# Another order of the pieces on every engine within a pass of a pipelined macaron block

## The chip, the cores and the metric

One Trainium2 chip, one of its cores. The core has four compute engines that run their own instruction streams and meet only at semaphores: PE (TensorE, matrix products), DVE (VectorE), ACT (ScalarE) and POOL (GpSimd); SP (SyncE) issues the transfers. The metric is the device time of one execution in microseconds.

## The reference, cut to what matters

The input is x of shape 8 x 512 x 128 in float32. Three blocks are added to it in turn.

```python
x = x + 0.5 * ffn(layernorm(x))      # block a
x = x + attention(layernorm(x))      # blocks b and c
x = x + 0.5 * ffn(layernorm(x))      # block e, the same weights
```

`ffn` is a mixture of 8 experts with one chosen per token. A gate product gives 8 logits; the highest wins; a running count over all 4,096 tokens drops tokens beyond the 512 places of an expert; the kept token is multiplied with its expert's 128 x 128 matrix and scaled by its probability. `attention` has 16 heads of width 8. Each query sees a window of 64 keys around it, and in a second softmax every 64th key of the sequence; both results are added and go through an output projection.

```python
logits = einsum('bnqhd,bnkhd->bhnqk', qb, kn) * scale   # blocks of 64 queries
attn_local = softmax(where(valid, logits, NEG))
attn_g = softmax(einsum('bnhd,bghd->bhng', q, kg) * scale)
out = (attn_local @ vn + attn_g @ vg) @ w_out + b_out
```

## The kernel before

A sequence of 512 tokens is one unit of work, in four tiles of 128 tokens. The program is a software pipeline of 14 rounds (-2 to 11), also called passes here. In a round each stage works on another sequence: `x` loads, `p` is the first layernorm, `g` the gate of both feed-forward blocks, `a` the first feed-forward block, `b` projections and maxima of the attention, `c` its weighing and output, `d` the third layernorm, `e` the second feed-forward block, `f` the store. The lags are in `LAG`. Stages `p`, `a`, `b`, `c` and `e` are all in rounds 3 to 6; round 7 lacks only `p`.

What each engine does in a round is written out by hand in its own `body(r)`: a list of calls under `if a:`, `if b:` and so on. An engine executes its list strictly in that order, so a piece whose input is late holds everything behind it on that engine.

PE writes six places in PSUM: bank `T`, banks `Y0` and `Y1`, bank `O`, and the double banks `S0` and `S1`. The table `USES` gives, for each bank, the order of its uses in a round; `e_exp0` is expert tile 0 of stage `e`. A use may start only when the one before it in the table has been read out. `PLACES`, `filled`, `emptied` and `claim` turn that table into semaphore values, so the order of `body` on PE and the order in `USES` have to match.

The path through a round, by the names of the pieces:

- `turn` (PE, line 547) transposes the normalised tokens into `T`; `evacuate` on ACT (line 849) copies them to `xt[0]` for `a`, `nt` for `b`, `xt[1]` for `e`.
- `q_k` (PE, line 610) projects. ACT copies out `qf`, `kf` (`fp32_qk`) and casts them (`higher_parts`, lines 904 and 906). `lower_parts` on DVE (lines 1178 to 1182) makes the remainders. SP (`stack`, lines 368 to 381) sends both through DRAM into the stacked layout `qx`, `ks`, which PE needs for `logits(r, "b", 0)`.
- `gate` (PE), `route`, `choose` and `keep` (DVE), `gate_exp` (ACT), `locations` and `gates_turned` (PE) make the gates; `bias` (PE, line 589) and `residual` (DVE, line 1128) start the sum of a feed-forward block, and then come the four `experts` tiles (PE, lines 601 to 603), each in two halves, `Y0` and `Y1`.
- For `a` DVE scales and adds the half in `Y0` (`combine`, lines 1142 to 1154), ACT scales the half in `Y1` (`scale_experts`, line 865), and POOL adds up (`combine`, lines 471 to 477). For `e` ACT scales both halves and POOL adds up (`combine_all`, lines 487 to 502), but for the last three sequences DVE takes one half (`combine_half`).
- `logits` (PE, line 665) with `"b"` feeds `block_max` on DVE (line 1216), eight blocks a round; with `"c"`, one round later, it feeds `exp` on ACT (line 880), then `weigh` (PE, line 684), `pair` (ACT, line 933), `weighed_turned` (PE, line 693), `normalise` and `add_global` (DVE, lines 1229 to 1238), `out_turned` (PE, line 707), ACT's copy `bt`, `project` (PE, line 713) and `attention_out` (DVE, line 1247).
- `statistics` and `layernorm` on DVE have `rsqrt` on POOL (line 459) between them. `add_bias` (POOL, line 465) adds the output bias to x1 for the round after.
- `second_buffers` (POOL, lines 449 and 450) fills the second set of buffers once, in round 0.

## Time and profile before

| | |
|---|---|
| median of 3 runs | 496.01 us (494.04 to 503.61) |
| profiled execution | 496.61 us |
| span, first to last instruction | 494.8 us |
| mean granted TensorE clock | 0.932 |
| busy: PE / DVE / ACT / POOL | 369.1 / 329.8 / 253.6 / 175.2 us |
| busy share: PE / DVE / ACT / POOL | 75 / 67 / 51 / 35% |
| chain that ended last: DVE / PE / ACT / issue / POOL | 36 / 33 / 18 / 10 / 2% |
| busy share of the 16 DMA engines | 25.1% |

Busy is the share of the span in which an engine had an instruction under way. The spans of matmuls overlap and their ends are modelled, so PE's share is not its load. The chain that ended last is followed back from the last instruction, at each step to what released it; "issue" is time in which an engine waited for nothing that the profile shows. The chain is spread over all the engines and over many lines, of which the largest has 9%.

### The profile page before, as it was taken

What the parts mean: (1) busy time and instruction counts of PE and PEld (TensorE: products, weight loads), DVE (VectorE), ACT (ScalarE), POOL (GpSimd) and SP (SyncE); (2) the same over time, 40 slices, a digit from 0 to 9 for tenths busy, and PEclk for the clock granted to TensorE, in tenths of its full rate; (3) what the DMA queues carried; (4) which work ended last, traced back from release to release, by engine and by line L of the source; (5) the groups of instructions that cost most, each with busy time, mean ns of one, the idle gap of its engine ahead of it and who ended that gap; (6) DMA issues with size and microseconds to landing.
All of it is one profiled execution on the core that took longest, in us unless ns stands there. A gap on an engine that the chain in (4) does not pass through costs nothing.

```text
span 494.8 us, 11599 instructions
## 1 busy us (share of the span) xinstructions
PE 369.1 (75%) x4387; PEld 245.0 (50%) x4387; DVE 329.8 (67%) x1001; ACT 253.6 (51%) x600; POOL 175.2 (35%) x255
## 2 busy tenths in 40 slices
PE   0645665987688878887889888888888876768664
PEld 0213333754475546554755465556555556555221
DVE  5672687479667876688557946884578554973553
ACT  0232323752484578457744676558635872265323
POOL 3353024022402573246403760277016720230325
PEclk9995788899799999999969998999899997999979
DMA  5600871370044005400450018000900063000000
GB/s 165 163 0 0 158 183 22 107 84 1 4 130 60 2 3 133 77 1 5 117 92 1 1 37 154 1 3 3 185 3 1 4 134 55 1 21 8 1 21 22
DMA packets 26723, 26.75 MB, mean 54 GB/s; under 512 B 3884, under 2 KB 22380, under 8 KB 26668
## 3 DMA queue, kind: packets, MB, share of 16 engines
q1 hardware_dynamic: 26668, 26.01, 25.1%
q8 instruction: 35, 0.57, 0.5%
q14 instruction: 20, 0.16, 0.1%
HBM read 17.09 MB, written 8.91 MB: 53 GB/s over the span
## 4 chain that ended last, share of the span: by engine, by line
DVE 36%; PE 33%; ACT 18%; issue 10%; POOL 2%; DVEq 0%; POOLq 0%; ACTq 0%
ACT scaled L865 9%; DVE rmax L1216 6%; PE bank_O L684 4%; PE bank_T L589 4%; PE bank_Y L610 3%; PE bank_Y L601 3%; ACT pr L880 3%; PE bank_S L665 3%; DVE acc L1145 3%; PE bank_Y L603 2%; PE bank_Y L602 2%; PE bank_T L547 2%; PE bank_T L693 2%; DVE acc L1128 2%; DVE xt_lo L1075 2%
## 5 line engine op out<-in xcount | busy, mean ns | idle before, releaser
L865 ACT ACTIVATE scaled<-bank_Y,gms 128x128 f32<-128x128 f32 x336 | 93.6, 375 | 99.9 <-PE bank_Y L603 99.8
L665 PE MATMUL bank_S<-qx,ks 114*128 114x128 f16 (+1 forms) x1024 | 83.0, 227 | 12.4 <-DVE rmax L1216 9.4
L665 PEld LDWEIGHTS bank_S<-qx,ks 114*128 114x128 f16 (+1 forms) x1024 | 68.2, 102 | 27.5 <-DVE rmax L1216 11.8
L1216 DVE TRANSPOSE_TENSOR_REDUCE rmax<-bank_S 128x32 f32<-128x1024 f32 x64 | 77.7, 1233 | 0.0
L880 ACT ACTIVATE pr<-bank_S 128x1024 f32<-128x1024 f32 x64 | 65.4, 1023 | 17.1 <-PE bank_S L665 17.1
L601 PE MATMUL bank_Y<-we_hi,xt_lo 128*128 128x512 f16 x128 | 51.1, 399 | 18.1 <-DVE odd L1145 5.2
L471 POOL TENSOR_TENSOR twos<-scaled 128x256 f32<-128x256 f32 x32 | 23.3, 729 | 108.0 <-ACT scaled L865 108.0
L459 POOL TENSOR_TENSOR rstd<-ve,mhalf 128x4 f32<-128x4 f32 x24 | 24.5, 1021 | 101.8 <-DVE ve L1047 101.2
L684 PE MATMUL bank_O<-pr,va 128*9 128x64 f32 x2048 | 45.2, 232 | 16.5 <-ACT osb L933 9.6
L602 PE MATMUL bank_Y<-we_hi,xt_hi 128*128 128x512 f16 x128 | 50.9, 398 | 0.0
L603 PE MATMUL bank_Y<-we_lo,xt_hi 128*128 128x512 f16 x128 | 50.5, 394 | 0.0
L684 PEld LDWEIGHTS bank_O<-pr,va 128*9 128x9 f32 x2048 | 32.8, 96 | 32.7 <-issue 28.5
L547 PE MATMUL bank_T<-cst,xn 128*128 128x128 f32 x96 | 19.5, 331 | 27.7 <-DVE onesb L1033 10.1
L1178 DVE TENSOR_TENSOR q<-qf,q 128x512 f16<-128x512 f32 x8 | 5.5, 694 | 51.0 <-ACT q L904 51.0
L601 PEld LDWEIGHTS bank_Y<-we_hi,xt_lo 128*128 128x128 f16 x128 | 12.9, 100 | 45.7 <-issue 31.0
L1069 DVE TENSOR_SCALAR xn<-x,mv,rstd 128x128 f32<-128x128 f32 x96 | 32.5, 446 | 3.2 <-POOL rstd L459 3.2
L487 POOL TENSOR_TENSOR fours<-scaled 128x512 f32<-128x512 f32 x20 | 25.3, 1267 | 24.7 <-ACT scaled L865 18.5
L484 POOL TENSOR_TENSOR twos<-scaled 128x256 f32<-128x256 f32 x12 | 8.7, 724 | 64.6 <-ACT scaled L865 64.6
L1128 DVE TENSOR_TENSOR acc<-bank_T,x 128x512 f32<-128x512 f32 x16 | 11.1, 692 | 30.3 <-PE bank_T L589 30.3
L933 ACT ACTIVATE osb<-bank_O 128x512 f32<-128x512 f32 x32 | 19.0, 595 | 21.6 <-PE bank_T L693 21.5
L547 PEld LDWEIGHTS bank_T<-cst,xn 128*128 128x128 f32 x96 | 12.3, 160 | 32.9 <-DVE onesb L1033 10.1
L1145 DVE SCALAR_TENSOR_TENSOR acc<-bank_Y,gms,acc 128x128 f32<-128x128 f32 x64 | 22.1, 346 | 8.3 <-PE bank_Y L603 7.8
(118 smaller groups left out, 700.1 us busy)
## 6 DMA issues: line engine op xcount, KB each, us to landing
ks<-k_parts SPq DMA_DIRECT2D x16, 384.0 KB, 7.9
k_parts<-k SPq DMA_DIRECT2D x8, 432.0 KB, 2.8
q_parts<-q SPq DMA_DIRECT2D x8, 384.0 KB, 2.4
qx<-q_parts SPq DMA_DIRECT2D x16, 192.0 KB
ks<-in_k_rows SPq DMA_DIRECT2D x2, 1056.0 KB
qx<-in_q_rows SPq DMA_DIRECT2D x2, 1056.0 KB
x<-in_x SPq DMA_DIRECT2D x8, 256.0 KB, 4.2
out<-y SPq DMA_DIRECT2D x8, 256.0 KB, 7.7
```

The costliest lines, as they stand in the source:

```text
L487: nc.gpsimd.tensor_tensor(fours[:, :, :], scaled[1][:, t % 2, 0:4, :], scaled[1][:, t % 2, 4:8, :], ALU.add)\
L547: last = nc.tensor.transpose(T[:, t * P:(t + 1) * P], xn[f][:, t, :], ident)
L601: nc.tensor.matmul(out, lo, we_hi[:, cols], start=True, stop=False, skip_group_check=True)
L602: nc.tensor.matmul(out, hi, we_hi[:, cols], start=False, stop=False, skip_group_check=True)
L603: nc.tensor.matmul(out, hi, we_lo[:, cols], start=False, stop=True, skip_group_check=True).then_inc(full[f"Y{n}"], 1)
L665: last = nc.tensor.matmul(bank[s][:, c * P:(c + 1) * P], ks[pb][0:rows, c, n % 2, (n // 2) * P:(n // 2 + 1) * P], qx[pb][0:rows, c, :, n * ...
L684: last = nc.tensor.matmul(O[32 * c:32 * c + VW, j * P + (n % 2) * W:j * P + (n % 2 + 1) * W], va[pb][:, n, h, :], pr[n % 2][:, h, :], star ...
L865: last = nc.scalar.activation(scaled[f][:, t % 2, slot, :], bank[n][:, (e - first) * P:(e - first + 1) * P], ACT.Copy, scale=gms[:, t, f, ...
L880: nc.scalar.activation(pr[n % 2][:, :, :].rearrange("p h w -> p (h w)"), bank[s][:, :], ACT.Exp).then_inc(read[s], 1)
L1069: nc.vector.tensor_scalar(xn[f][:, t, :], src[:, t, :], mv[f][:, t, 0:1], rstd[f][:, t:t + 1], ALU.subtract, ALU.mult)\
L1145: ins = nc.vector.scalar_tensor_tensor(out=half[:, t, :], in0=src, scalar=gms[:, t, 0, e:e + 1], in1=half[:, t, :], op0=ALU.mult, op1=ALU.add)
L1216: nc.vector.tensor_reduce(rmax[:, n // 4, :, n % 4, :], bank[s][:, :].rearrange("p (h v q) -> p h v q", v=2, q=32), AX.X, ALU.max, apply_t ...
```

## The change

Each engine's `body(r)` lists its pieces in another order, and `USES` is rewritten to match. PE's order at the start of a round is now transposes of `a` and two blocks of logits first; out_turned 0 and the first expert tile of `a` come right behind the bias of `a`. DVE begins a round with `statistics_x`. POOL makes the second buffers ahead of `rsqrt` in round 0, adds the bias after `combine(r, 0)`, takes `combine_all` 0 of `e` ahead of `combine` 1, and `combine_all` 1 behind `combine` 3. ACT's list follows. Two waits are new: `add_bias` waits until the last output tile of the round before has been read, and `attention_out` of tile 0 waits for `x1b_ready`. `Round.whole` and PE's `warm` are defined and called by nobody. SP's list is the same.

```diff
-    "T": "e_xt b_nt a_xt g_gate b_lg g_loc g_gmt a_bias e_bias c_ot0 c_ot1 c_ot2 c_ot3 b_pgt b_vg".split(),
-    "Y0": "b_q b_v0 c_og0 a_exp0 c_wo0 c_og1 a_exp1 c_wo1 e_exp0 c_og2 a_exp2 c_wo2 e_exp1 c_og3 a_exp3 c_wo3 e_exp2 e_exp3".split(),
-    "Y1": "b_k b_v1 c_bt0 a_exp0 c_bt1 a_exp1 e_exp0 c_bt2 a_exp2 e_exp1 c_bt3 a_exp3 e_exp2 e_exp3".split(),
+    "T": "a_xt b_nt e_xt g_gate b_lg g_loc c_ot0 g_gmt a_bias e_bias c_ot1 c_ot2 c_ot3 b_pgt b_vg".split(),
+    "Y0": "b_q b_v0 c_og0 a_exp0 c_wo0 c_og1 a_exp1 e_exp0 c_og2 e_exp1 c_wo1 a_exp2 c_og3 a_exp3 c_wo2 c_wo3 e_exp2 e_exp3".split(),
...
     return self.seq(stage) % 2
 
+def whole(self):
+
+    return all(s in self.stages for s in "pabce")
+
 def halved(self, stage):
 
     return self.seq(stage) >= HALVED
...
 def add_bias(r):
 
     pb = r.buf("b")
+    if r.ran("b", 2):
+        pool.wait_ge(read["Y0"], r.emptied("Y0", "c_wo3", 1))
     pool.wait_ge(sems["x1_ready"], r.nth("x1_ready", TILES, "b"))
     nc.gpsimd.tensor_tensor(x1b[pb][:, :, :], x1[pb][:, :, :], bout_s[:, :].unsqueeze(1).broadcast_to([P, TILES, P]), ALU.add)\
         .then_inc(sems["x1b_ready"], 1)
...
 def body(r):
     p, a, b, d, e = (s in r.stages for s in "pabde")
-    if b:
-        add_bias(r)
+    if r.i == 0:
+        second_buffers()
     if p:
         rsqrt(r, 0, "p")
-    if r.i == 0:
-        second_buffers()
     if a:
         combine(r, 0)
-        combine(r, 1)
+    if b:
+        add_bias(r)
     if e:
         combine_all(r, "e", 0)
     if a:
+        combine(r, 1)
         combine(r, 2)
+        combine(r, 3)
     if e:
         combine_all(r, "e", 1)
     if a:
-        combine(r, 3)
+        rsqrt(r, 1, "a")
     if d:
         rsqrt(r, 2, "d")
     if a:
...
+
+def warm(r, n, use, full_rounds, other_rounds):
+
+    k = full_rounds if r.whole() else other_rounds
+    if k:
+        pe.wait_ge(read[n], PLACES[n][use, r.i] + 1)
+    for _ in range(k):
+        nc.tensor.matmul(bank[n][:, 0:SEQ], onesb[:, :], trib[:, :].unsqueeze(1).broadcast_to([P, TILES, P]), start=True, stop=True,
+                         skip_group_check=True)
...
 
 def body(r):
     g, a, b, c, e = (s in r.stages for s in "gabce")
+    if a:
+        turn(r, 0, "a_xt", "a")
     if c:
         logits(r, "c", 0)
+        logits(r, "c", 1)
+    if b:
+        turn(r, 1, "b_nt", "b")
+    if c:
+        weigh(r, 0)
     if e:
         turn(r, 2, "e_xt", "e")
-    if c:
-        logits(r, "c", 1)
-    if b:
-        turn(r, 1, "b_nt", "b")
-    if c:
-        weigh(r, 0)
-    if a:
-        turn(r, 0, "a_xt", "a")
     if b:
         q_k(r)
     if g:
         gate(r)
+    if b:
+        values(r)
     if c:
         logits(r, "c", 2)
-    if b:
-        values(r)
-    if c:
         weigh(r, 1)
+    if b:
+        global_logits(r)
+    if c:
         logits(r, "c", 3)
-    if b:
-        global_logits(r)
-    if c:
+        logits(r, "c", 4)
         weigh(r, 2)
-        logits(r, "c", 4)
     if g:
         locations(r)
     if c:
+        global_out(r, 0)
         weigh(r, 3)
+        weighed_turned(r, 0)
         logits(r, "c", 5)
+        logits(r, "c", 6)
     if g:
         gates_turned(r)
     if c:
...
     if a:
         bias(r, 0, "a")
     if c:
-        logits(r, "c", 6)
+        out_turned(r, 0)
+    if a:
+        experts(r, 0, "a", 0)
     if e:
         bias(r, 1, "e")
     if c:
+        logits(r, "c", 7)
         weigh(r, 5)
-        weighed_turned(r, 0)
-        logits(r, "c", 7)
-        global_out(r, 0)
-        weigh(r, 6)
-        out_turned(r, 0)
-    if a:
-        experts(r, 0, "a", 0)
-    if c:
-        weigh(r, 7)
+        project(r, 0)
         weighed_turned(r, 1)
-        project(r, 0)
+        global_out(r, 1)
     if b:
         logits(r, "b", 0)
     if c:
-        global_out(r, 1)
+        weighed_turned(r, 2)
+    if a:
+        experts(r, 0, "a", 1)
     if b:
         logits(r, "b", 1)
-    if c:
-        out_turned(r, 1)
-    if a:
-        experts(r, 0, "a", 1)
-    if c:
-        weighed_turned(r, 2)
-        project(r, 1)
-    if b:
         logits(r, "b", 2)
     if e:
         experts(r, 1, "e", 0)
+    if c:
+        weigh(r, 6)
     if b:
         logits(r, "b", 3)
     if c:
         global_out(r, 2)
-    if b:
-        logits(r, "b", 4)
-    if c:
-        out_turned(r, 2)
-    if a:
-        experts(r, 0, "a", 2)
-    if c:
-        weighed_turned(r, 3)
-        project(r, 2)
-    if b:
-        logits(r, "b", 5)
+        weigh(r, 7)
+        out_turned(r, 1)
     if e:
         experts(r, 1, "e", 1)
-    if b:
+    if c:
+        weighed_turned(r, 3)
+        project(r, 1)
+    if a:
+        experts(r, 0, "a", 2)
+    if b:
+        logits(r, "b", 4)
         maxima_turned(r, 0)
+    if c:
+        global_out(r, 3)
+    if b:
+        global_turned(r)
+    if c:
+        out_turned(r, 2)
+    if a:
+        experts(r, 0, "a", 3)
+    if b:
+        logits(r, "b", 5)
+    if c:
+        project(r, 2)
+    if b:
+        global_values(r)
+    if c:
+        out_turned(r, 3)
+    if b:
         logits(r, "b", 6)
     if c:
-        global_out(r, 3)
+        project(r, 3)
     if b:
         logits(r, "b", 7)
-    if c:
-        out_turned(r, 3)
-    if a:
-        experts(r, 0, "a", 3)
-    if c:
-        project(r, 3)
-    if b:
-        global_turned(r)
     if e:
         experts(r, 1, "e", 2)
-    if b:
-        global_values(r)
-    if e:
         experts(r, 1, "e", 3)
     if b:
         maxima_turned(r, 1)
...
 
 def body(r):
     g, a, b, c, e = (s in r.stages for s in "gabce")
+    if a:
+        evacuate(r, "T", "a_xt", xt[0][:, :], T[:, :])
     if c:
         exp(r, 0)
+    if b:
+        evacuate(r, "T", "b_nt", nt[:, HALO:HALO + SEQ], T[:, :])
+    if c:
+        exp(r, 1)
+    if a:
+        upper_tokens(r, 0, "a")
     if e:
         evacuate(r, "T", "e_xt", xt[1][:, :], T[:, :])
-    if c:
-        exp(r, 1)
-    if b:
-        evacuate(r, "T", "b_nt", nt[:, HALO:HALO + SEQ], T[:, :])
-    if a:
-        evacuate(r, "T", "a_xt", xt[0][:, :], T[:, :])
     if b:
         fp32_qk(r)
+        higher_parts(r)
     if e:
         upper_tokens(r, 1, "e")
-    if b:
-        higher_parts(r)
-    if c:
-        exp(r, 2)
     if g:
         gate_exp(r)
-    if a:
-        upper_tokens(r, 0, "a")
+    if c:
+        exp(r, 2)
+        pair(r, 0)
+    if b:
+        values(r)
...
     if t == 0 and "e" in r.stages:
 
         dve.wait_ge(read["T"], r.emptied("T", "e_bias"))
+    if t == 0:
+        dve.wait_ge(sems["x1b_ready"], r.nth("x1b_ready", 1, "c"))
     dve.wait_ge(full["Y0"], r.filled("Y0", f"c_wo{t}"))
     nc.vector.tensor_tensor(x2[:, t, :], Y0[:, 0:P], x1b[r.buf("c")][:, t, :], ALU.add).then_inc(read["Y0"], 1)
 
...
     p, g, a, b, c, d, e = (s in r.stages for s in "pgabcde")
+    if p:
+        statistics_x(r)
+    if a:
+        lower_tokens(r, 0, "a")
+    if g:
+        route(r)
     if b:
         lower_parts(r)
     if g:
-        route(r)
         choose(r)
-    if a:
-        lower_tokens(r, 0, "a")
+    if b:
+        global_shift(r)
     if e:
         lower_tokens(r, 1, "e")
-    if b:
-        global_shift(r)
     if g:
         keep(r)
+    if c:
+        normalise(r, 0)
+        add_global(r, 0)
+    if b:
+        global_probs(r)
     if r.i == 0:
         lower_experts()
-    if p:
-        statistics_x(r)
     if a:
         residual(r, 0, "a", x0[r.buf("a")])
+        combine(r, 0)
     if e:
         residual(r, 1, "e", x2)
-    if b:
-        global_probs(r)
-    if c:
-        normalise(r, 0)
-        add_global(r, 0)
+    if c:
+        attention_out(r, 0)
+        normalise(r, 1)
+        add_global(r, 1)
+    if b:
+        block_max(r, 0)
+    if a:
+        combine(r, 1)
+    if b:
+        block_max(r, 1)
+    if c:
+        normalise(r, 2)
     if p:
         layernorm(r, 0, "p", x0[r.buf("p")])
-    if a:
-        combine(r, 0)
-    if c:
-        normalise(r, 1)
-        attention_out(r, 0)
-        add_global(r, 1)
-    if b:
-        block_max(r, 0)
-    if a:
-        combine(r, 1)
-    if c:
-        normalise(r, 2)
-        attention_out(r, 1)
-    if b:
-        block_max(r, 1)
     if e and r.halved("e"):
         combine_half(r, "e", 0)
+    if c:
+        add_global(r, 2)
     if b:
         block_max(r, 2)
-    if c:
-        add_global(r, 2)
-    if b:
-        block_max(r, 3)
-    if a:
-        combine(r, 2)
-    if c:
-        normalise(r, 3)
-        attention_out(r, 2)
-    if b:
-        block_max(r, 4)
     if e and r.halved("e"):
         combine_half(r, "e", 1)
     if b:
+        block_max(r, 3)
+    if c:
+        attention_out(r, 1)
+        normalise(r, 3)
+    if a:
+        combine(r, 2)
+    if c:
...
```

## Rows read from the trace of the kernel before

**Rows 1.** Busy time by stretch between query projections: length, then each engine, clock, DMA.
```profile
core 0: us, PE busy (x) PEld busy (x) DVE busy (x) ACT busy (x) POOL busy (x), PEclk, DMA share, GB/s
45.10:88.00 42.90, 28.41 (x201) 17.33 (x200) 28.39 (x80) 14.21 (x32) 9.95 (x15) 0.78 0.50 105
88.00:135.20 47.20, 36.74 (x512) 26.73 (x512) 34.38 (x109) 23.70 (x47) 10.86 (x16) 0.91 0.28 51
135.20:184.70 49.50, 41.94 (x547) 28.65 (x546) 36.60 (x111) 32.56 (x80) 17.49 (x26) 1.00 0.25 49
184.70:235.50 50.80, 42.10 (x547) 28.64 (x546) 37.34 (x111) 32.69 (x80) 22.85 (x33) 1.00 0.26 53
235.50:289.90 54.40, 46.38 (x547) 31.45 (x546) 37.33 (x111) 32.87 (x80) 22.89 (x33) 0.91 0.24 49
...
341.30:392.40 51.10, 42.74 (x541) 29.08 (x540) 35.06 (x98) 32.76 (x80) 21.21 (x31) 0.97 0.24 47
392.40:494.80 102.40, 70.44 (x901) 45.59 (x901) 56.62 (x182) 43.06 (x98) 28.30 (x46) 0.92 0.15 32
```

**Rows 2.** Waits: engine, line, for whom: us in total, times, longest.
```profile
ACT scaled L865 <- PE bank_Y L603: 99.8, 59, 6.5
DVE q L1178 <- ACT q L904: 51.0, 8, 7.5
```

**Rows 3.** Groups by line: count | busy us, mean ns | idle before.
```profile
L865 ACT ACTIVATE scaled<-bank_Y,gms 128x128 f32<-128x128 f32 x336 | 93.6, 375 | 99.9 <-PE bank_Y L603 99.8
L1216 DVE TRANSPOSE_TENSOR_REDUCE rmax<-bank_S 128x32 f32<-128x1024 f32 x64 | 77.7, 1233 | 0.0
...
L487 POOL TENSOR_TENSOR fours<-scaled 128x512 f32<-128x512 f32 x20 | 25.3, 1267 | 24.7 <-ACT scaled L865 18.5 <-DVE xn L1069 6.2
```

**Rows 4.** Timeline of round 7: start, us, engine, instruction, idle before.
```profile
337.53 1.07 ACT L880 ACTIVATE pr<-bank_S 128x1024 f32<-128x1024 f32 x1
344.99 1.04 ACT L906 ACTIVATE k<-kf 128x1024 f16<-128x1024 f32 x1
345.12 0.69 DVE L1178 TENSOR_TENSOR q<-qf,q 128x512 f16<-128x512 f32 x1 [6.06 <-ACT q L904]
...
355.68 1.26 PE L589 MATMUL bank_T<-bexp_s,gmt 64*128 64x512 f32 x2
...
360.60 0.52 PE L684 MATMUL bank_O<-pr,va 128*9 128x64 f32 x24 [1.46 <-issue]
...
363.22 0.38 PE L601 MATMUL bank_Y<-we_hi,xt_lo 128*128 128x512 f16 x1
...
367.43 1.24 DVE L1216 TRANSPOSE_TENSOR_REDUCE rmax<-bank_S 128x32 f32<-128x1024 f32 x1
...
385.15 4.36 ACT L865 ACTIVATE scaled<-bank_Y,gms 128x128 f32<-128x128 f32 x16 [0.30 <-PE bank_Y L603]
```

**Rows 5.** Key transfer: landing by the page, its issue in round 7, the wait in round 1.
```profile
ks<-k_parts SPq DMA_DIRECT2D x16, 384.0 KB, 7.9
...
350.44 0.82 SPq L381 DMA_DIRECT2D ks<-k_parts  x2
...
63.98 1.07 PE L665 MATMUL bank_S<-qx,ks 112*128 112x128 f16 x16 [1.34 <-DMA ks<-k_parts]
```

**Rows 6.** Timeline of rounds -1 and 0.
```profile
9.82 0.22 DVE L1033 CAST onesb<-cst 128x128 bf16<-128x128 f32 x1
...
21.98 5.75 DVE L1069 TENSOR_SCALAR xn<-x,mv,rstd 128x128 f32<-128x128 f32 x4
...
22.03 0.63 PE L603 MATMUL bank_Y<-we_lo,xt_hi 128*128 128x512 f16 x1
...
22.89 3.50 POOL L450 MEMSET qx<- 48x4096 f32 x1
...
27.65 0.34 DVE L1145 SCALAR_TENSOR_TENSOR acc<-bank_Y,gms,acc 128x128 f32<-128x128 f32 x1
```

**Rows 7.** Timeline of round 8.
```profile
414.87 0.61 PE L684 MATMUL bank_O<-pr,va 128*9 128x64 f32 x15 [3.00 <-issue]
...
418.58 1.24 DVE L1216 TRANSPOSE_TENSOR_REDUCE rmax<-bank_S 128x32 f32<-128x1024 f32 x1
```

More of the change, by code:

```diff
@@ L727, in body @@
                     weigh(r, 0)
-                if a:
-                    turn(r, 0, "a_xt", "a")
+                if e:
+                    turn(r, 2, "e_xt", "e")
                 if b:
@@ L738, in body @@
                 if c:
+                    logits(r, "c", 2)
                     weigh(r, 1)
-                    logits(r, "c", 3)
                 if b:
@@ L982, in body @@
                 if c:
+                    evacuate(r, "Y1", "c_bt0", bt[0][:, :], Y1[:, 0:P])
                     exp(r, 6)
-                    pair(r, 2)
-                    exp(r, 7)
-                    evacuate(r, "Y1", "c_bt0", bt[0][:, :], Y1[:, 0:P])
                 if a:
@@ L989, in body @@
                 if c:
-                    pair(r, 3)
-                    evacuate(r, "Y1", "c_bt1", bt[1][:, :], Y1[:, 0:P])
+                    pair(r, 2)
+                    exp(r, 7)
                 if a:
@@ L1319, in body @@
                 if b:
+                    block_max(r, 2)
+                if e and r.halved("e"):
+                    combine_half(r, "e", 1)
+                if b:
                     block_max(r, 3)
+                if c:
+                    attention_out(r, 1)
+                    normalise(r, 3)
                 if a:
```

81 lines of the change are left out of this document (39 added, 42 removed).

## The prediction

> **What bounds the kernel now.** I cut the span at the query projection of each pass and read the busy times of each stretch [rows 1]. A pass with all stages takes about 51 us. In it PE is busy 42 to 46 us (a union of modelled spans, so not a floor), DVE 35 to 37, ACT 33, POOL 17 to 23. No engine is full: the pass is a chain of hand-offs. The waits say where it has slack. DVE stands 51.0 us in eight waits for the high part of q, and ACT stands 99.8 us for the expert matmuls [rows 2]. The timeline of one such pass (round 7, in which only stage `p` is missing) shows the chain [rows 4]. I count from the first exp on ACT, at 337.53. The copy of k starts at 7.5 and DVE has then idled 6.06 us; the bias matmul of `a` starts at 18.2; the first expert matmul of `a` at 25.7; the first block maximum at 29.9; the last scaling of `e` ends at 389.5, which is 52.0. Between 18.2 and 25.7 PE does logits 6, the bias of `e` (which waits for DVE to empty bank T), weighings 5 and 6, a transpose, logits 7, global_out 0 and out_turned 0, with an issue stall of 1.46 us inside. DVE cannot begin its long run of eight maxima of 1.23 us [rows 3] and four combines until they are over.
>
> **The change, stage by stage, in a pass with all stages.** But for two waits, no instruction is added or dropped, so only positions count. `warm` and `whole` are defined and never called: nothing. I worked out when each piece can start in the new order: it follows its predecessor on the engine, and what it waits for, with lengths as they stand in the rows.
>
> Head. ACT now takes xt of `a`, exp 0, nt, exp 1, upper part of `a`, xt of `e`, qf, kf and the copies of q and k. An exp takes 1.0 us [rows 4]. This list is the old list but for one 0.6 us piece that moves ahead and one that moves behind. The copy of k starts near 6.7 instead of 7.5. DVE fills its 6.06 us idle stretch with the statistics of x (1.5 us) and the lower part of `a` (0.6 us), which stood in the chain or just behind it. Stage gain: 0.7 us.
>
> Routing up to the bias. Keys in parts, choice, global shift, location counts and `keep` stay serial on DVE and PE in both orders. The choice no longer has both lower parts of tokens behind it, and gates_turned is not held by exps. The bias of `a` starts at about 15.8 instead of 18.2. Gain to here 2.4 us.
>
> Bias to first expert tile. Only out_turned 0 is now between them (bias 0.93 us, transpose 0.15 us). The first expert matmul of `a` starts near 16.9 instead of 25.7. global_out 0, weighed_turned 0 and logits 5 and 6 have moved ahead of the bias, into PE time in which it waited for DVE; the bias of `e`, logits 7 and weighing 5 have moved behind it, where they run while DVE combines tile 0. Weighings 6 and 7 go further back, between expert tiles. Gain to here 8.8 us.
>
> First tile to first maximum. DVE has combine 0 (1.5 us), residual of `e` (0.7), attention_out 0, normalise 1 and add_global 1 (1.1 together), and PE must finish logits 7, weighing 5, project 0, weighed_turned 1, global_out 1 and the logits of `b` 0 in the same time. It comes to 22.0 against 29.9. Gain to here 7.9 us.
>
> Maxima to end. The same eight maxima, three combines, and four expert tiles of `e` are left, plus what was moved back. Banks Y0 and Y1 are handed over one use at a time: experts e0 at 24.8, e1 at 28.2, a2 at 31.3, a3 at 34.4, e2 at 39.4, and two scalings of 2.17 us each at the end (8 times 375 ns with overlap [rows 3]). The last scaling ends at 44.7. The stage is 22.7 us long against 22.1 before, so nothing is gained here and 0.6 us is lost. At the border of the passes both layernorms now end after the scalings of the pass before are nearly done: that of x1 0.9 us and that of x2 2.2 us into the pass, and turn of `b` and turn of `e` are wanted at 1.4 and 2.3. It just fits.
>
> So a pass loses 7.9 - 0.6 = 7.3 us from 51.4 (the mean of the five passes with all or nearly all stages [rows 1]; one of the five is not shown and took 51.4), which makes 44.1. Two terms go back on. The 1.46 us issue stall stood in the stretch I shortened [rows 4]; such stalls will fall elsewhere, and I add 1.5. The half-clock stretches of PE cost something too. The pass at clock 1.00 took 50.8 and that at 0.91 took 54.4 [rows 1], 0.4 us per hundredth. For the mean of the new ones I allow 0.97, 1.2 us. With 0.2 us for loose hand-offs a new pass is **47.0 us**; five of them give 5 x 4.4 = **22.0 us**.
>
> **The other rounds.** Round 0: the two POOL memsets of the second buffers (4.5 us) went behind the rstd of x, and the layernorm of x on DVE ran into them: it took 5.75 us instead of 1.1, and DVE began combine 0 at 27.65 although PE's last matmul of that tile began at 22.03 [rows 6]. They now come right after the first layernorm, at 9.8 to 14.4, where DVE has little to do, and the combine comes before the layernorm. Gain 4.5 us. Round 1 (no `c`, `e`) is held by the key transfer in the middle [rows 5]; turn of `b` no longer has turn of `a` behind it, and combine 3 is earlier: 2 us. Round 2 (no `e`), 47.2 us [rows 1]: the same shortening of bias to first maximum, but bounded by the transfer: 3.5 us. Round 8 (no `a`) has its first maximum at 418.58, 29.1 us after the scalings of round 7, with a 3.00 us issue stall before it [rows 7]; in the new order that would be near 22, and I take 5 us, keeping part of the stall. Round 9: weighed_turned and project of the first tiles are under way while the exps still run, but combine_half 2 now precedes the statistics of x2: 1.5 us. Round 10 is the same chain: 0.
>
> Sum: 22.0 + 4.5 + 2 + 3.5 + 5 + 1.5 = 38.5 us. The profiled execution took 496.6 (span 494.8), within 0.6 of the median 496.0. So 496.6 - 38.5 = **458 us**.
>
> **The two new waits.** POOL's add_bias waits for the last attention_out of the pass before: that is over some 20 us earlier. It now stands behind combine 0 and ahead of the first combine of `e`; its reader, attention_out 0 of the next pass with its wait for x1b_ready, comes 40 us later. No cost, bounded by 0 and 1.8 us (its own length) a pass. The rank of combine_all e1 behind combine a3 on POOL matters more: it is ready at 41.9 in my timetable, and scale e3 wants it at 42.5. A tree of `e` starts with a 1.27 us sum [rows 3], so 0.6 us of slack is thin; if lost, some 1 us a pass.
>
> **The memsets and the port.** The 5.75 us layernorm beside a 3.50 us POOL memset [rows 6] shows that one blocks the other. The Trainium skill (SBUF — State Buffer, "Who interferes with whom") says that GpSimd and a VectorE copy, cast or tensor_scalar in a two-port mode take a shared pair exclusively and that the second one fully blocks; the trace agrees. It speaks against the new place too: the cast of onesb starts at 9.82, 0.01 us before the first memset can, and PE's first matmul waits for it.
>
> **Rivals.**
> 1. *The cast loses that race.* DVE's cast is held until 14.4, everything starts 4.5 us later and round 0 gains nothing: 458 + 4.5 = 462.5. For: the layernorm was held just so. Against: the cast is first in my arithmetic. Chance 0.15.
> 2. *The transfer becomes the bound.* The key transfer is issued 12.9 us into the pass now (350.44), 12.1 in the new order; 7.9 us later is 20.0, and PE wants it at 21.3. In round 1 PE did wait 1.34 us for it [rows 5]. If it lands 1.5 us late in seven passes, PE and all behind logits b0 slip: 458 + 10.5 = 469. Against: 7.9 is the median, and 1.3 us are left. Chance 0.15.
> 3. *The chain re-forms.* The shortening comes back as waits for Y0 and Y1, which now alternate faster between `a`, `e` and `c`. If half is left, each full pass gains 2 us and the others 8 in all: 496.6 - 18 = 479; if a sixth is left, 490. For: 99.8 us of waits for these banks [rows 2]. Chance 0.14.
> 4. *PE's clock falls: slower.* Its place is the head of the pass, where logits 0, logits 1 and turn of `a` now run before ACT has finished the old pass, so PE idles until nt is there. Round 1, the emptiest, has a granted clock of 0.78 [rows 1]. At 0.4 us per hundredth a pass at 0.78 costs 8.8 us over the full clock: 45.8 + 8.8 = 54.6, 3.2 more than now. Five make +16, rounds 2 and 8 come out even, the rest gains 8: about 505. It decides below a mean clock of 0.86. Against: the middle of a pass is denser than before, and the passes at 1.00 had gaps as large. Chance 0.05.
>
> My forecast keeps 0.51. **The range** of 8 in 10 is 445 to 482: the low end is a pass at 45.0 (five save 32) with 19 elsewhere; the high end takes in rivals 1 and 2 and part of 3. A difference under 2% (486 to 506) is about what cannot be told from no change. Forecast, rivals 1 and 2 and 0.07 of rival 3 are faster by more: 0.88. The other 0.07 of rival 3, with 0.01 of rival 4, is within: 0.08. Slower by over 2%: 0.04.
>
> **What would show it.** The first expert tile of `a` less than 18 us after exp 0, and the first maximum near 22; DVE's wait for the copy of q down from 51 to under 25 us in total; the border to border time near 47; the layernorm of x in round 0 at 1.1 us. A wait of PE for the key transfer in full passes would show rival 2, ACT's scaling waiting for POOL's y the thin slack, a PE clock under 0.86 rival 4. The forecast is wrong if maxima to end takes over 25 us.

## The result, and the profile after

The changed kernel takes 458.41 us (median of four runs, 454.25 to 459.24) against 496.81 us for the kernel before, run beside it. The ratio is 0.9226, with a 95% interval of 0.9158 to 0.9294: 7.7% faster. The forecast was 458.0 us. The profiled execution, from which the rows below come, took 454.25 us and is the shortest of the four.

The page of the changed kernel: busy time and share of the span, then the chain that ended last, then two groups by line (count | busy, mean ns | idle before), then the key transfer with its median time to landing.

```profile
span 452.5 us, 11606 instructions
PE 366.4 (81%) x4387; PEld 241.3 (53%) x4387; DVE 335.4 (74%) x1001; ACT 251.2 (56%) x600; POOL 173.5 (38%) x255
PE 47%; DVE 33%; DMA 8%; ACT 5%; issue 4%; POOL 2%; SPq 0%; DVEq 0%; POOLq 0%; ACTq 0%
L1226 DVE TRANSPOSE_TENSOR_REDUCE rmax<-bank_S 128x32 f32<-128x1024 f32 x64 | 77.7, 1232 | 5.2 <-PE bank_S L680 5.2
L1079 DVE TENSOR_SCALAR xn<-x,mv,rstd 128x128 f32<-128x128 f32 x96 | 41.0, 488 | 5.5 <-POOL rstd L463 5.5
ks<-k_parts SPq DMA_DIRECT2D x16, 384.0 KB, 7.4
```

The maxima cost what they did [rows 3] and the transfer lands as fast as it did [rows 5]. The waits of the changed kernel, in the form of [rows 2]:

```profile
ACT scaled L875 <- PE bank_Y L618: 84.3, 48, 5.5
PE bank_T L562 <- DVE xn L1079: 17.1, 30, 5.9
DVE q L1188 <- ACT q L914: 0.7, 2, 0.4
```

DVE's wait for the copy of q has gone from 51.0 us [rows 2] to 0.7. ACT waits 15.5 us less for the expert matmuls. The row in the middle is the one to notice: PE waits 17.1 us for layernorms, against 8.8 in the kernel before.

Now the same stretches as [rows 1], here cut at each copy of q, with the same columns. The first row is round 2, the next five are the passes with all or nearly all stages.

```profile
81.93:124.28 42.35, 35.40 (x513) 26.40 (x513) 34.56 (x109) 23.06 (x49) 11.01 (x16) 0.96 0.29 56
124.28:171.51 47.23, 43.31 (x547) 28.95 (x547) 38.57 (x111) 32.27 (x81) 22.81 (x33) 0.96 0.24 51
171.51:218.61 47.10, 43.11 (x545) 28.77 (x545) 38.57 (x111) 32.29 (x82) 22.49 (x33) 0.96 0.27 56
218.61:264.50 45.89, 41.90 (x549) 28.52 (x549) 38.59 (x111) 32.28 (x81) 21.33 (x31) 1.00 0.28 58
264.50:311.97 47.47, 43.16 (x547) 28.93 (x547) 37.80 (x102) 32.28 (x81) 23.32 (x34) 0.96 0.25 51
311.97:359.25 47.28, 43.19 (x543) 28.68 (x543) 35.12 (x97) 31.39 (x80) 22.54 (x32) 0.96 0.25 51
359.25:452.50 93.25, 69.88 (x892) 44.16 (x891) 57.51 (x182) 42.00 (x97) 21.53 (x38) 0.88 0.15 35
```

The five passes take 235.0 us, 47.0 each; the kernel before took 257.5 between the same cuts. The one pass at a granted clock of 1.00 took 45.9, the four at 0.96 took 47.1 to 47.5; the kernel before took 49.5 and 50.8 in its two passes at 1.00 [rows 1]. The other gains, in the profiled runs: the first copy of q comes 5.45 us earlier (43.62 against 49.07), round 1 is 3.8 shorter, round 2 is 4.5 shorter, and what follows the last copy is 6.1 shorter. With 22.5 for the five passes that is the 42.3 us between the two spans.

The timeline of the pass that starts at 258.09, which is round 6 (start, length, engine, instruction, idle time before it):

```profile
257.43 1.11 DVE L1079 TENSOR_SCALAR xn<-x,mv,rstd 128x128 f32<-128x128 f32 x4
258.09 1.08 ACT L890 ACTIVATE pr<-bank_S 128x1024 f32<-128x1024 f32 x1
258.62 1.28 POOL L493 TENSOR_TENSOR fours<-scaled 128x512 f32<-128x512 f32 x1
258.67 3.18 DVE L1079 TENSOR_SCALAR xn<-x,mv,rstd 128x128 f32<-128x128 f32 x4
259.98 0.73 POOL L497 TENSOR_TENSOR twos<-fours 128x256 f32<-128x256 f32 x1
260.78 0.46 POOL L499 TENSOR_TENSOR ones<-twos 128x128 f32<-128x128 f32 x1
261.32 0.45 POOL L508 TENSOR_TENSOR y<-ones,acc 128x128 f32<-128x128 f32 x1
262.28 0.60 ACT L859 ACTIVATE xt<-bank_T 128x512 f32<-128x512 f32 x1 [1.19 <-PE bank_T L562]
265.45 1.05 ACT L916 ACTIVATE k<-kf 128x1024 f16<-128x1024 f32 x1
274.63 1.12 PE L604 MATMUL bank_T<-bexp_s,gmt 64*128 64x512 f32 x2
275.85 0.38 PE L616 MATMUL bank_Y<-we_hi,xt_lo 128*128 128x512 f16 x1
281.98 1.24 DVE L1226 TRANSPOSE_TENSOR_REDUCE rmax<-bank_S 128x32 f32<-128x1024 f32 x1
299.72 4.37 ACT L875 ACTIVATE scaled<-bank_Y,gms 128x128 f32<-128x128 f32 x16 [2.10 <-PE bank_Y L618]
```

Counted from the exp at 258.09: copy of k 7.4, bias of `a` 16.5, first expert tile 17.8, first maximum 23.9, end of the last scaling 46.0. That is the best of the rounds whose second layernorm is slow. All five, counted in the same way, with the granted clock of the first 8 us after exp 0 and the end of the last scaling:

| round | clock | copy of k | bias of `a` | first expert tile | first maximum | end |
|---|---|---|---|---|---|---|
| 3 | 0.95 | 6.6 | 15.8 | 17.0 | 22.5 | 44.5 |
| 4 | 0.79 | 9.0 | 18.2 | 19.4 | 24.9 | 47.0 |
| 5 | 0.79 | 8.8 | 18.2 | 19.4 | 25.0 | 47.0 |
| 6 | 1.00 | 7.4 | 16.5 | 17.8 | 23.9 | 46.0 |
| 7 | 0.79 | 8.5 | 17.7 | 18.9 | 24.4 | 46.5 |

The first two DVE rows of the timeline are the two layernorms, equal work on equal tiles. The change also puts that of x1 ahead of that of x2 on DVE; in the kernel before x2 came first. That of x1 takes 1.11 us. That of x2 takes 3.18 beside four of POOL's sums, and the turn of `e`, the copy of xt behind it and the query projection wait for it. At the head of round 3, where POOL has no sums of `e` yet, it takes 1.11.

### The profile page after: what moved, and what is told of

Read it like the earlier page. It is cut to its first block, busy times and chain, and to the rows that moved or that the text cites. A ratio compares the mean times of both kernels' runs of the same rounds, so it can differ in the third digit from the quotient of the medians.

```text
span 452.5 us, 11606 instructions
## 1 busy us (share of the span) xinstructions
PE 366.4 (81%) x4387; PEld 241.3 (53%) x4387; DVE 335.4 (74%) x1001; ACT 251.2 (56%) x600; POOL 173.5 (38%) x255
## 4 chain that ended last, share of the span: by engine, by line
PE 47%; DVE 33%; DMA 8%; ACT 5%; issue 4%; POOL 2%; SPq 0%; DVEq 0%; POOLq 0%; ACTq 0%
DVE rmax L1226 8%; DVE xn L1079 7%; PE bank_S L680 6%; DMA ks<-k_parts 6%; PE bank_O L699 5%; PE bank_Y L625 5%; PE bank_Y L616 4%; PE bank_T L572 4%; PE bank_T L604 3%; PE bank_Y L618 3%; PE bank_Y L617 3%; DVE st L1049 3%; DVE acc L1155 2%; PE bank_T L708 2%; PE bank_Y L715 2%
## 5 line engine op out<-in xcount | busy, mean ns | idle before, releaser
L680 PE MATMUL bank_S<-qx,ks 114*128 114x128 f16 (+1 forms) x1024 | 76.1, 224 | 10.7 <-DVE rmax L1226 6.0
L680 PEld LDWEIGHTS bank_S<-qx,ks 114*128 114x128 f16 (+1 forms) x1024 | 65.8, 100 | 26.6 <-DVE rmax L1226 8.6
L616 PE MATMUL bank_Y<-we_hi,xt_lo 128*128 128x512 f16 x128 | 50.0, 391 | 14.6 <-ACT scaled L875 5.1
L562 PE MATMUL bank_T<-cst,xn 128*128 128x128 f32 x96 | 24.0, 339 | 27.8 <-DVE xn L1079 17.1
L1079 DVE TENSOR_SCALAR xn<-x,mv,rstd 128x128 f32<-128x128 f32 x96 | 41.0, 488 | 5.5 <-POOL rstd L463 5.5
L699 PE MATMUL bank_O<-pr,va 128*9 128x64 f32 x2048 | 41.0, 221 | 2.0 <-ACT pr L890 2.0
L616 PEld LDWEIGHTS bank_Y<-we_hi,xt_lo 128*128 128x128 f16 x128 | 13.2, 103 | 43.8 <-issue 25.8
L699 PEld LDWEIGHTS bank_O<-pr,va 128*9 128x9 f32 x2048 | 29.4, 91 | 12.0 <-issue 3.2
L562 PEld LDWEIGHTS bank_T<-cst,xn 128*128 128x128 f32 x96 | 13.5, 155 | 36.8 <-issue 11.0
L1155 DVE SCALAR_TENSOR_TENSOR acc<-bank_Y,gms,acc 128x128 f32<-128x128 f32 x64 | 21.8, 340 | 6.8 <-PE bank_Y L618 6.8
L943 ACT ACTIVATE osb<-bank_O 128x512 f32<-128x512 f32 x32 | 19.4, 606 | 13.0 <-PE bank_O L699 12.9
L572 PEld LDWEIGHTS bank_T<-wg_s,xt 128*128 128x128 f32 x128 | 19.8, 232 | 10.2 <-issue 5.4
L1049 DVE BATCH_NORM_STATS2 st<-x 128x6 f32<-128x128 f32 x96 | 20.4, 273 | 3.4 <-POOL x L483 2.2
```

The lines of the kernel that those rows point to most:

```text
L562: last = nc.tensor.transpose(T[:, t * P:(t + 1) * P], xn[f][:, t, :], ident)
L572: last = nc.tensor.matmul(T[:, at:at + E], xt[f][:, t * P:(t + 1) * P], wg_s[:, :], start=True, stop=True, skip_group_check=True)
L616: nc.tensor.matmul(out, lo, we_hi[:, cols], start=True, stop=False, skip_group_check=True)
L680: last = nc.tensor.matmul(bank[s][:, c * P:(c + 1) * P], ks[pb][0:rows, c, n % 2, (n // 2) * P:(n // 2 + 1) * P], qx[pb][0:rows, c, :, n * ...
L699: last = nc.tensor.matmul(O[32 * c:32 * c + VW, j * P + (n % 2) * W:j * P + (n % 2 + 1) * W], va[pb][:, n, h, :], pr[n % 2][:, h, :], star ...
L1049: last = nc.vector.bn_stats(st[f][:, t, :], src[:, t, :])
```

## The experiments

Each was timed beside the kernel before on the same chip. The first four rows, the next four and the last four are three groups, each on a chip of its own; medians are compared within a group, and ratios across groups.

| run | median us | ratio to before, 95% interval |
|---|---|---|
| changed kernel again (`after_again`) | 457.33 | 0.9276 [0.9214, 0.9338] |
| `hold_d` | 444.76 | 0.8975 [0.8871, 0.9080] |
| `tile0_back` | 469.91 | 0.9488 [0.9387, 0.9590] |
| `memset_back` | 462.25 | 0.9345 [0.9263, 0.9427] |
| `before_memset` | 493.1 | 0.9897 [0.9843, 0.9952] |
| `before_stat` | 492.0 | 0.9887 [0.9808, 0.9966] |
| `stat_back` | 461.16 | 0.9311 [0.9253, 0.9370] |
| `warm8` | 457.35 | 0.9232 [0.9174, 0.9289] |
| `hold_again` | 440.95 | 0.8838 [0.8781, 0.8895] |
| `hold_tile0` | 452.54 | 0.9062 [0.8992, 0.9132] |
| `ln_order` | 470.99 | 0.9440 [0.9374, 0.9506] |
| `lower_back` | 478.71 | 0.9559 [0.9468, 0.9651] |

**The changed kernel again.** No edit.

> The changed kernel itself, run beside the others on the same chip so that they can be compared with it: 458.4 us within 1%.

457.33 us. Its five passes take 235.9 us, at clock 0.96 or 0.97 throughout. Round 1 took 42.2 us, so its gain of 3.8 does not repeat; round 2 took 41.4. Below, a pass is compared at equal clock: 45.9 for the changed kernel at 1.00, about 47.2 at 0.96.

**POOL held for the second layernorm.**

```diff
                 if a:
                     hold(r, 1, "a")
+                if d:
+                    hold(r, 2, "d")
```

> The changed kernel with one more wait on POOL: combine_all 2 of e waits until the layernorm of x2 is done as well. In the changed kernel that layernorm takes 3.1 us instead of 1.1 beside POOL's sums, and ACT waits 1.2 us for the transpose of e behind it. Theory A (the collision with POOL is what lengthens it and it is on the path): it takes 1.1 us again, each of rounds 3 to 7 is 1.0 to 1.6 us shorter, 458.4 - 6 = 452. Rival B (the transpose is wanted no earlier, or POOL's later sums of e hold the scalings of the next pass): no change or 1 us a pass longer, 458 to 463.

12.6 us faster than the changed kernel on the same chip, twice what was expected. The head of round 7, in the run made again later (`hold_again`, no edit against `hold_d`), timeline as above:

```profile
299.58 1.11 DVE L1081 TENSOR_SCALAR xn<-x,mv,rstd 128x128 f32<-128x128 f32 x4
300.81 1.11 DVE L1081 TENSOR_SCALAR xn<-x,mv,rstd 128x128 f32<-128x128 f32 x4
302.06 1.27 POOL L493 TENSOR_TENSOR fours<-scaled 128x512 f32<-128x512 f32 x1 [1.28 <-issue]
```

POOL's sums start when both are over, and the layernorm of x2 takes 1.11 us. That is 2.07 us of DVE time. The other part is the clock. Stretches of 3 us at the head of round 7, columns as in [rows 1], first the changed kernel, then `hold_again`, whose stretches lie at the same distance from exp 0 (304.41 and 300.22):

```profile
300.00:303.00 3.00, 2.12 (x12) 0.96 (x11) 2.86 (x14) 2.98 (x13) 2.16 (x4) 1.00 0.01 3
303.00:306.00 3.00, 2.33 (x55) 1.92 (x53) 2.86 (x12) 3.00 (x9) 2.56 (x3) 1.00 0.01 3
306.00:309.00 3.00, 2.19 (x20) 1.10 (x7) 3.00 (x5) 1.67 (x3) 2.77 (x5) 0.70 0.06 10
309.00:312.00 3.00, 3.00 (x12) 1.58 (x10) 0.87 (x1) 1.46 (x4) 2.29 (x4) 0.73 0.01 1
```

```profile
295.81:298.81 3.00, 2.12 (x12) 0.96 (x11) 2.86 (x14) 2.98 (x13) 2.17 (x4) 1.00 0.01 3
298.81:301.81 3.00, 2.33 (x55) 1.92 (x53) 2.86 (x15) 3.00 (x9) 1.53 (x2) 1.00 0.01 3
301.81:304.81 3.00, 3.00 (x30) 1.93 (x16) 0.81 (x2) 2.86 (x5) 2.59 (x3) 1.00 0.06 10
```

The first two stretches are alike, PE busy 2.12 and 2.33 us. In the third, in which the slow layernorm runs, PE is busy 2.19 us in the changed kernel and all the 3.00 with the hold. In the changed kernel the granted clock falls in it: it is 0.50 (the lower level, 1.2 of 2.4 GHz) from 308 to 310 and 1.00 again from 311, and the two matmuls of the query projection take 1.92 us in place of 1.03. The other three passes at 0.96 fall at the same place, the turn of `e` and the query projection. With the hold the clock stays at 1.00 in all five passes:

```profile
126.87:170.64 43.77, 40.94 (x547) 28.17 (x547) 36.04 (x111) 32.06 (x81) 18.19 (x26) 1.00 0.27 55
170.64:216.20 45.56, 41.21 (x547) 28.21 (x547) 37.29 (x111) 32.26 (x81) 23.48 (x33) 1.00 0.29 59
216.20:260.62 44.42, 41.24 (x547) 28.21 (x547) 37.38 (x111) 32.25 (x81) 23.48 (x33) 1.00 0.30 60
260.62:304.83 44.21, 41.02 (x547) 28.18 (x547) 36.06 (x102) 32.25 (x81) 23.48 (x33) 1.00 0.27 54
304.83:348.83 44.00, 40.97 (x543) 27.88 (x543) 34.32 (x97) 31.42 (x79) 22.29 (x32) 1.00 0.27 54
```

A pass is 45.9 - 44.2 = 1.7 us shorter at equal clock, and 1.3 us more where the clock no longer falls. The 45.6 has a stall of PE's own issue of 1.17 us in it. The fall itself is not certain: one of the five passes of the changed kernel had the same slow layernorm at its end (258.67) and no fall, though PE was busy 2.12, 2.33 and 1.90 us in the three stretches. Over the seven profiled runs with the slow layernorm the clock fell in 22 of the 35 heads of rounds 4 to 8 (from 1 in 5 in `tile0_back` and `warm8` to 5 in 5 in `after_again` and `memset_back`), and in none of the 15 in the three runs with the hold.

> The changed kernel with GpSimd's last two sums of e held until the layernorm of x2 is done, unchanged from its first run: the base on the same chip for the others of this call, and whether its 445 us stands. Expected 441 to 449 us, clean passes 44.2 us. Rival: the first run was a fortunate one and the time lies at 450 or above.

440.95 us: the gain stands. This version beats both kernels.

**The two layernorms in the other order.** The kernel before had x2 first, and POOL's one hold waits for x1; so in the kernel before the hold covered both.

```diff
-                if a:
-                    layernorm(r, 1, "a", x1[r.buf("a")])
+                if d:
+                    layernorm(r, 2, "d", x2)
                 if b:
                     query_max(r, 1)
-                if d:
-                    layernorm(r, 2, "d", x2)
+                if a:
+                    layernorm(r, 1, "a", x1[r.buf("a")])
```

> The changed kernel with VectorE's last three pieces in the other order: layernorm of x2, query maximum 1, layernorm of x1, with no new wait on GpSimd. GpSimd's old hold then covers both layernorms. Theory A (four tensor_scalars of VectorE beside GpSimd's sums are what made the layernorm of x2 take 3.2 us): both take 1.1 us, clean passes 44 to 45.5 us, total 445 to 450. Rival B (the gain with the hold came from the later GpSimd sums of e2 as such, or from the turn of x1 coming first): the layernorm of x1 comes 1.1 to 1.3 us later than with the hold, so the passes give most of the gain back: 46 to 47 us, total 453 to 458.

470.99 us: slower than either theory allowed. The border of passes, DVE:

```profile
265.52 0.17 DVE L1057 TENSOR_SCALAR ve<-mv 128x4 f32<-128x4 f32 x1
266.81 1.11 DVE L1079 TENSOR_SCALAR xn<-x,mv,rstd 128x128 f32<-128x128 f32 x4 [1.12 <-POOL rstd L463]
267.84 0.28 DVE L1232 TENSOR_REDUCE nmax<-bank_O 128x32 f16<-128x128 f32 x1
268.04 1.11 DVE L1079 TENSOR_SCALAR xn<-x,mv,rstd 128x128 f32<-128x128 f32 x4
```

Both take 1.11 us, so theory A's cause of the slow layernorm is confirmed: it is the sums beside it that stretch it. But the order has a price that neither theory had. POOL works out the rstd of x1 first; DVE, which now wants that of x2 first, idles 1.12 us, and the query maximum and x1 stand behind. Exp 0 of this pass starts at 266.24, so x1 is normalised 2.9 us into the pass instead of 0.5, and PE waits 2.48 us for it. The passes came to 47.5 to 48.4, at clock 0.96 in all five: the clock falls at their heads with no slow layernorm there, behind this wait of PE. The new order of the changed kernel was right; what it lacked was the hold.

**The first expert tile back behind the bias of `e`, logits 7 and weighing 5**, in the changed kernel and in the one with the hold:

```diff
-                if a:
-                    experts(r, 0, "a", 0)
                 if e:
                     bias(r, 1, "e")
                 if c:
                     logits(r, "c", 7)
                     weigh(r, 5)
+                if a:
+                    experts(r, 0, "a", 0)
+                if c:
                     project(r, 0)
```

> The changed kernel with one thing undone on PE: the bias of e, logits 7 and weighing 5 stand ahead of the first expert tile of a again. Theory A (the gain is the short way from the bias of a to the first expert tile): the bias of e must wait for DVE's residual of a (about 1.9 us after the bias of a starts) and takes 0.9, logits 0.55, weighing 0.55, so the tile starts 3 us later in each of the five passes with a and e, and 1.1 us later in round 2; 458.4 + 15 to 17 = 473 to 476. Rival B (the gain sits at the head of the pass, in DVE's filled idle stretch; the moved pieces only change places): under 1 us a pass, 458 to 463.

> The changed kernel with the hold for the layernorm of x2, and on TensorE the bias of e, logits 7 and weigh 5 back ahead of the first expert tile of a. Theory A (the earlier first tile is worth its whole two pieces once the head is clean, the stall of the head had hidden part of it): 2.5 to 3.5 us a pass against the same kernel with the tile early, 457 to 462. Rival B (what follows catches up, as it did without the hold, where the move back cost 1 to 1.5 us in most passes): 1 to 1.5 us a pass, 450 to 453.

12.6 us in the one (469.91 against 457.33), 11.6 in the other (452.54 against 440.95). The passes, with the columns of [rows 1], of `tile0_back` and of `hold_tile0`:

```profile
228.79:276.79 48.00, 41.95 (x547) 28.26 (x547) 38.48 (x111) 32.16 (x81) 21.10 (x31) 1.00 0.28 55
```

```profile
219.87:266.42 46.55, 41.31 (x547) 28.21 (x547) 37.18 (x111) 32.13 (x82) 23.45 (x33) 1.00 0.28 57
```

At equal clock the move is worth 48.0 - 45.9 = 2.1 us a pass without the hold and 46.55 - 44.2 = 2.3 with it. So what had looked like a small price (48.0 against 47.2) was the clock: four of the five passes with the tile late kept 1.00. The fifth, 51.0 at 0.97, also has an issue stall of 1.07 us. In `tile0_back` rival B falls, and A's mechanism holds at a smaller size than it gave (2.1 a pass, not 3; 469.91 in total, below its 473 to 476). In `hold_tile0` neither is met: the total lies in rival B's range, but that was reckoned from 445 us, and the 2.3 us a pass lie between its 1 to 1.5 and A's 2.5 to 3.5.

**The lower parts of q and k back at the head of DVE's queue.**

```diff
+                if b:
+                    lower_parts(r)
                 if p:
                     statistics_x(r)
                 if a:
                     lower_tokens(r, 0, "a")
                 if g:
                     route(r)
-                if b:
-                    lower_parts(r)
```

> The changed kernel with one piece of VectorE put back: the lower parts of q and k (with the copy for the global keys) ahead of the statistics of x, the lower tokens of a and the gate's first two pieces. Theory A (VectorE's wait at the head for the copy of q was most of the 4.4 us a pass): VectorE idles about 2 to 3 us again ahead of the copy, the gate's chain and the bias of a come 1.5 to 2.5 us later, total 465 to 470. Rival B (TensorE's order alone made the head, VectorE's 75% leaves it room to catch up before the bias of a): at most 0.5 us a pass, 456 to 461.

DVE's wait for the copy of q is back:

```profile
DVE q L1188 <- ACT q L914: 37.2, 8, 6.7
```

Two passes at clock 1.00 took 47.4 and 47.5, which is 1.5 us more than 45.9: the lower end of theory A. The total of 478.71 lies above both theories. In the profiled run (481.21 us, the longest of its four, the shortest being 473.15) two passes hold most of that excess, 53.0 us in round 2 and 55.3 in round 5, with these two stalls of PE's own issue in them; what follows the stalls in these passes was not followed up.

```profile
99.74 0.40 PE L699 MATMUL bank_O<-pr,va 128*9 128x64 f32 x13 [2.91 <-issue]
250.90 0.62 PE L699 MATMUL bank_O<-pr,va 128*9 128x64 f32 x16 [4.78 <-issue]
```

**The statistics of x**: back behind `keep` in the changed kernel (`stat_back`), and to the head of DVE's queue in the kernel before (`before_stat`).

```diff
-                if p:
-                    statistics_x(r)
                 if a:
                     lower_tokens(r, 0, "a")
...
                 if g:
                     keep(r)
+                if p:
+                    statistics_x(r)
```

> The changed kernel with one thing undone on DVE: the statistics of x stand behind keep again. Theory A (in the new order nothing hides them there, since normalise 0 and the emptying of bank T for gates_turned follow): 1.5 us in each of rounds 1 to 6 minus what PE spends meanwhile, 458.4 + 5 to 9 = 463 to 467. Rival B (still hidden): 458 to 459.

> The kernel before with one thing changed: DVE takes the statistics of x first in a round, in the stretch in which it idled 6.06 us for q, not behind keep. Theory A (these 1.5 us stood in a stretch where DVE waited for the bias anyway): no change in the passes, 495 to 498. Rival B (the filled idle stretch is a real part of the gain): 1.5 us in each of rounds 1 to 6, 496.8 - 9 = 488.

`stat_back`: the median is 3.8 us above that of `after_again`, on another chip; by ratio it is 0.9311 against 0.9276, which is within the intervals, and 461.16 lies between its two theories. Its passes: 46.4 at clock 1.00 and 47.3 to 48.0 (mean 47.8) at 0.96, so 0.5 to 0.6 us each. In the kernel before, the same move leaves the passes where they were: 51.3 us at clock 0.97, against 51.4 at that clock in the kernel before, since DVE waits there for the copy of q right behind. So theory A was right of the passes, and the median of 492.0 is still below its range. What the trace shows as gain is in round 0, which neither theory had: the first copy of q comes at 44.95 instead of 49.07. POOL of `before_stat`:

```profile
12.98 1.01 POOL L459 TENSOR_TENSOR rstd<-ve,mhalf 128x4 f32<-128x4 f32 x1 [4.36 <-DVE ve L1047]
14.94 3.50 POOL L450 MEMSET qx<- 48x4096 f32 x1
```

The statistics feed the rstd, behind which the memsets stand: earlier statistics alone move the memset from 22.89 [rows 6] to 14.94, clear of the layernorm.

**The memsets of the second buffers**: back behind the rstd in the changed kernel (`memset_back`), and ahead of it in the kernel before (`before_memset`).

```diff
-                if r.i == 0:
-                    second_buffers()
                 if p:
                     rsqrt(r, 0, "p")
+                if r.i == 0:
+                    second_buffers()
```

> The changed kernel with only round 0 of POOL undone: the second buffers are made behind the rstd of x again. Theory A (round 0 gained by the new place of the memsets): POOL's memsets then start near 15.6 instead of 9.8 and end near 20.2, before the layernorm of x on DVE, which now stands behind two combines: so most of the gain stays, 458 to 459. Rival B (the place alone made the gain, the DVE order had nothing to do with it): 458.4 + 4.5 = 463.

> The kernel before with one thing changed: POOL makes the second buffers ahead of the rstd of x in round 0. Theory A (the layernorm of x was held by the POOL memset only): that layernorm takes about 1.1 us instead of 5.75 and DVE begins combine 0 near 23.1; 4.5 us faster, 496.8 - 4.5 = 492.3. Rival B (what was held there is covered again in rounds 0 and 1, by the key transfer): under 1 us, 496 to 497.

In the kernel before, the move alone brings the layernorm of round 0 to 1.11 us (from 5.75 [rows 6]) and the first copy of q to 42.64, 6.4 us earlier; the median gains 2.3 us of them (493.1 against 495.38), between its two theories, and where the rest went was not followed up. In the changed kernel the undoing moves the first copy from 43.62 to 45.26 only, because the statistics are early there too. For round 0 the two moves do one thing twice. The median of `memset_back`, 462.25, is 4.9 us above `after_again` all the same, next to rival B's 463 and not in A's 458 to 459; the intervals of the two ratios overlap, and the trace shows 1.6 us of it in round 0.

**Eight more matmuls ahead of the turn of `b`**, where PE has gaps (into a bank that is then overwritten).

```diff
                 if b:
+                    warm(r, "Y0", "b_q", 0, 8)
                     turn(r, 1, "b_nt", "b")
```

> The changed kernel with eight extra matmuls of 512 columns into bank Y0 ahead of the transposes of b in the rounds that lack a stage (1, 2, 7 and 8); their result is overwritten. They measure what the low clock costs there: PE ran at half clock in the head of round 1. Theory A (the projections and the gate of these rounds run at half clock and are on the path): the 3.4 us that the projections q and k take in round 1 become 1.7, about 2 us less in round 1 and 1 us in each of the others, less 1.7 to 3.4 us where PE was not idle: 455 to 459. Rival B (PE has no idle time there): 1.7 us longer in each of rounds 2, 7 and 8, 462 to 464.

457.35 us, no change by ratio. That is inside theory A's range, but the 2 us in round 1 that it named did not come (42.5 us against 42.2 in `after_again`); rival B's 462 to 464 falls. The function takes 0 in a pass with all stages and 8 in the others. The two passes that end with such a head (46.2 and 45.9 us) were at clock 1.00, but so were two of the three without it (45.7 each; the third, at 0.96, took 47.1). So this run shows again what the clock costs, and does not tell whether more work at the head keeps it up.

## Why the prediction was right

The total, 458.0 against 458.41, came from steps of which most held in size and some were off in opposite ways, so that it is this close is in part luck. The profiled execution gained 42.3 us where the forecast had 38.5; that of `after_again` (span 458.0) gained 36.9: 5.4 up to the first copy of q, none in round 1, 5.4 in round 2, 21.6 in the five passes and 4.6 behind them.

That the order of the pieces is the cause rests on the undoings. At clock 1.00 the kernel before took 50.2 us a pass on the mean of two and the changed kernel 45.9, which is 4.3 less. Undone one at a time, the early expert tile costs 2.1 us, the place of the lower parts 1.5 and that of the statistics 0.5: 4.1 in all, if they add up. The new orders of ACT and POOL and the turn of `a` at the head were not undone by themselves.

1. **Head: the gain did not come.** Forecast 6.7 for the copy of k; measured 7.4 in round 6, which is no earlier than before (7.5), and 8.5 to 9.0 in the rounds where the clock fell. The cause is the layernorm of point 6: it is 6.6 in round 3, whose head has a layernorm of 1.11 us, and 5.6 with the hold. DVE's idle stretch filled as said (51.0 to 0.7 us). By the undoings, the place of the lower parts was worth 1.5 us a pass and that of the statistics 0.5 to 0.6.
2. **Routing up to the bias.** 15.8 forecast, 16.5 measured in round 6: the 0.7 us of the head, and no more. Where the clock fell it is 17.7 to 18.2, no better than the 18.2 of [rows 4].
3. **Bias to first expert tile.** 1.1 forecast, 1.2 measured in all five, from 7.5 before. The largest single step, and right. But the sign that I gave, a first tile less than 18 us after exp 0, came in two rounds of five (17.0 and 17.8; 18.9 to 19.4 in the others), because of the head.
4. **First tile to first maximum.** 5.1 forecast, 5.5 measured in four rounds and 6.1 in round 6, with an issue stall of 0.56 us inside. The first maximum comes at 22.5 to 25.0 in place of 22.0; with the hold it is at 21.8 to 22.0 in rounds 5 to 7 (`hold_again`).
5. **Maxima to end.** 22.7 forecast, 22.0 to 22.1 measured; rival 3's loss over Y0 and Y1 did not come, and the point at which the forecast was to be called wrong (25) was far off.
6. **"It just fits" at the border: wrong.** I placed the layernorm of x2 at its old 1.1 us and looked only at the new order of DVE. In the kernel before, POOL's hold on the layernorm of x1 covered that of x2 as well, because x2 came first; the 6.2 us of POOL waiting for DVE's layernorms stood in [rows 3], and I used that row for a duration alone. With x2 last, POOL's sums run beside it: 3.18 us, and 1.7 us a pass on the path (`hold_again`). The layernorm of round 0, which was to take 1.1 us, takes 2.07 beside POOL's sums of `a` (26.45 in the trace).
7. **Stalls 1.5 and clock 1.2: the sum right, the terms not.** The pass worked out without them, 44.1, is what `hold_again` shows (44.0 to 44.4 in its last three, 45.6 and 43.8 in the others). The layernorm took, by luck, just the 1.5 + 0.2 us that I had given to stalls and loose hand-offs; the longest issue stall in the changed kernel is 0.56 us. The clock cost 1.3 in four passes of five, 1.1 on the mean. The same layernorm brings that about here, since with the hold it does not fall, but not every time, and another wait of PE does it too (`ln_order`).
8. **The other rounds.** Round 0: 4.5 forecast, 5.45 measured, but the cause is two moves that stand in for one another, of which I had named one. Round 1: 2, measured 3.8 and, in the second run, 0. Round 2: 3.5, measured 4.5 and 5.4. Rounds 8 to 10: 6.5, measured 6.1 and 4.6.
9. **The thin slack on POOL.** The y of tile 1 is written at 301.38 to 301.83 in the pass of the timeline, and the scaling that needs it can begin at about 301.9 (299.72 and 2.18 for the first eight). The sixteen scalings stand in one row with no idle time: 0.07 us was left of the 0.6.

The rivals. The cast of onesb won its race, by 0.01 us (9.82 against the memset's 9.83); what the memsets held instead was a tiny tensor_scalar, harmlessly:

```profile
9.82 0.22 DVE L1043 CAST onesb<-cst 128x128 bf16<-128x128 f32 x1
9.83 1.21 POOL L453 MEMSET va<- 128x1152 f32 x1 [1.21 <-DVE xn L1079]
12.64 1.87 DVE L1057 TENSOR_SCALAR ve<-mv 128x4 f32<-128x4 f32 x1
15.15 0.19 DVE L1091 TENSOR_REDUCE lmax<-bank_T 128x4 f32<-128x32 f32 x1 [0.58 <-PE bank_T L572]
```

The key transfer was waited for three times, 4.5 us in all, in rounds 1, 2 and 8, and in no full pass; with the hold the passes are 3 us shorter and it still is not the bound. Rival 4 had the right place, the head of the pass, with the cause that it named, PE idle there, but the clock of a pass is 0.96 and not 0.78, and the pass is faster even so.

## What to carry to other kernels

When the order of two pieces on one engine is changed, look at every wait on another engine that names either of them: a hold that waited for the last of two now waits for the first, and what it kept apart runs together. A row that says that an engine waits may be a protection and not a loss; ask what would overlap if it went. Compare passes at equal granted clock before an edit is judged, since here a piece worth 2.1 us a pass looked like 0.8.
